# A graph network on one core: GpSimd's gather loop in runs of 14 batches, with a full wait at the start of each run

**Trace summary.** One profiled execution on the slowest core, in us unless ns is written; L12 is line 12 of the kernel. 1 busy time (PEld: TensorE's weight loads), 2 busy tenths in 40 slices (PEclk: granted clock), 3 DMA queues, 4 the chain that ended last, 5 costly groups with the idle time before them and its releaser, 6 DMA issues.

```text
span 5011.1 us, 21845 instructions
## 1 busy us (share of the span) xinstructions
PE 485.4 (10%) x2377; PEld 339.6 (7%) x2377; DVE 2854.2 (57%) x4386; ACT 2109.5 (42%) x2140; POOL 3416.0 (68%) x3610
## 2 busy tenths in 40 slices
PE   4510000000000000000029700000000000000007
PEld 3300000000000000000017500000000000000004
DVE  7728888888888888888868622222222222222223
ACT  3404444444444444444437644443344433443432
POOL 4676666666666666666644377777777777777766
PEclk8755555555555555555559955555555555555558
DMA  9995555555555555555536433333333333333334
GB/s 361 379 336 192 203 189 194 201 189 197 203 184 200 198 187 202 195 189 202 191 102 131 101 102 103 102 102 110 102 102 102 102 108 105 102 102 102 102 101 140
DMA packets 235482, 816.45 MB, mean 163 GB/s; under 512 B 67005, under 2 KB 93789, under 8 KB 185242
## 3 DMA queue, kind: packets, MB, share of 16 engines
q0 software_dynamic: 143232, 344.58, 24.4%
q1 hardware_dynamic: 77464, 457.58, 23.9%
q10 hardware_dynamic: 14722, 13.70, 0.8%
HBM read 455.00 MB, written 354.21 MB: 161 GB/s over the span
## 4 chain that ended last, share of the span: by engine, by line
POOL 29%; DVE 19%; issue 17%; DVEq 10%; DMA 8%; ACT 8%; PE 5%; ACTq 3%; SPq 0%; POOLq 0%
POOL arena L635 28%; DMA q_edges<-arena 7%; DVE arena L1743 5%; DVE ps L1727 5%; DVEq L1769 4%; ACT ps L1047 4%; DVE ps L1623 3%; ACTq L1066 2%; DVEq L1710 2%; PE ps L1314 2%; PE ps L1303 2%; ACT arena L1042 2%; ACT arena L1081 1%; DVEq L1772 1%; DVEq L1775 1%
## 5 line engine op out<-in xcount | busy, mean ns | idle before, releaser
L635 POOL DMA_INDIRECT arena<-kv_tab,idx x1568 | 1486.6, 948 | 681.6 <-issue 580.5
L635 POOL DMA_INDIRECT arena<-h_tab,idx x1568 | 1483.3, 946 | 520.9 <-issue 497.5
L1920 DVE SCALAR_TENSOR_TENSOR ps<-arena,keep,ps 128x128 f32<-128x128 f32 x97 | 42.5, 438 | 1490.0 <-ACT ps L1185 1490.0
L1081 ACT COPY arena<-arena 128x1024 f32<-128x1024 f32 x196 | 360.3, 1934 | 797.2 <-DVE arena L1743 797.2
L1185 ACT COPY ps<-arena 128x2048 f32<-128x2048 f32 x97 | 348.0, 3587 | 771.7 <-DMA arena<-h_tab,idx 771.7
L1198 ACT COPY arena<-arena 128x2048 f32<-128x2048 f32 x97 | 354.2, 3652 | 402.3 <-DVE arena L1927 402.3
L1623 DVE TENSOR_TENSOR_SCAN ps<-arena,ps 128x256 f32<-128x256 f32 (+2 forms) x584 | 503.0, 861 | 0.3
L1743 DVE TENSOR_TENSOR_SCAN arena<-arena,ps 128x1024 f32<-128x1024 f32 x196 | 445.7, 2274 | 7.5 <-issue 0.4
L1927 DVE TENSOR_TENSOR_SCAN arena<-arena,ps 128x1024 f32<-128x1024 f32 x194 | 433.1, 2274 | 7.5 <-issue 0.4
L1047 ACT COPY ps<-arena 128x1024 f32<-128x1024 f32 x196 | 361.3, 1876 | 10.2 <-DMA arena<-q_edges 4.1
L635 POOL DMA_INDIRECT arena<-states,node_idx x196 | 192.3, 981 | 115.2 <-issue 64.6
(11 more groups left out here) (249 smaller groups left out, 2448.6 us busy)
## 6 DMA issues: line engine op xcount, KB each, us to landing
states<-arena SPq DMA_DIRECT2D x98, 1152.0 KB, 5.4
q_edges<-arena SPq DMA_DIRECT2D x98, 1024.0 KB, 6.3
arena<-q_edges SPq DMA_DIRECT2D x98, 1024.0 KB, 7.8
states<-arena SPq DMA_DIRECT2D x98, 1024.0 KB, 4.1
arena<-kv_tab,idx POOLq DMA_INDIRECT x1568, 2.8
arena<-h_tab,idx POOLq DMA_INDIRECT x1568, 2.5
kv_tab<-arena ACTq DMA_DIRECT2D x14, 896.0 KB, 11.9
arena<-kv_tab SPq DMA_DIRECT2D x14, 448.0 KB, 5.2
```

The lines of the kernel that those rows point to most:

```text
L635: pool.indirect_dma_start(to, None, tab, bass.IndirectOffsetOnAxis(ap=at, axis=0)).then_inc(done, 16)
L1081: done = nc.scalar.copy(stb[k][:, :, half * HF:(half + 1) * HF].rearrange("p b f -> p f b"), sums_flat[:, half * HF * B:(half + 1) * HF * ...
```

**Starting point.**

| | us |
|---|---|
| median of 3 runs | 5011.85 |
| lowest and highest | 5010.54 and 5015.76 |
| profiled execution, its own time | 5012.73 |
| its span in the trace | 5011.1 |
| GpSimd busy | 3416.0 (68% of the span) |
| VectorE busy | 2854.2 (57%) |
| ScalarE busy | 2109.5 (42%) |
| gathers from `h_tab`, first and last start | 2862.1 and 4845.8 |

**Reference program.**

```python
h = jnp.maximum(_layernorm(x, axis=-1), 0.0)
x = x + _L1_gnn_ref(h, src, dst, ...)

def _L1_gnn_ref(feat, src, dst, eps, W1, b1, W2, b2):
    msgs = feat[src]
    neigh = jax.ops.segment_sum(msgs, dst, num_segments=feat.shape[0])
    h = (1.0 + eps[0]) * feat + neigh
    h = jax.nn.relu(h @ W1 + b1)
    return h @ W2 + b2
```

**Patch.** The loop of GpSimd in the neighbour sum goes over runs of 14 batches instead of pairs, so its body is written out 14 times, and the first run stands ahead of the loop. The first batch of each later run waits until all n batches before it have been turned, the others until n - 1 have. The other engines keep their loops over pairs.

```diff
+RUN = 14
+assert BATCHES % RUN == 0 and RUN % 2 == 0
...
-            def batch_d(i, first):
-
-                for k in range(2):
-                    n = i * 2 + k
+            def run_d(i, first):
+
+                for m in range(RUN):
+                    n, k = i * RUN + m, m % 2
                     pool.wait_ge(idx1_set, n + 1)
-                    if not first:
-                        pool.wait_ge(rows_turned, n - 1)
+                    if not (first and m < 2):
+                        pool.wait_ge(rows_turned, n if m == 0 else n - 1)
                     settle(pool)
                     for b in range(B):
                         gather(rows[k][:, b, :], h2_tab, idx[k][:, b:b + 1], rows_in[k])
-            repeat(pool, BPAIRS, batch_d)
+            repeat(pool, BATCHES // RUN, run_d)
```

**Forecast.** The prediction took GpSimd's gathers to bound the neighbour sum, one every 1.25 us. Six full waits at 5.0 to 6.9 us each, 30 to 41 us in all, came on top of the kernel's time: 5046 us, range 5037 to 5058.

**After the run.** The edit cost 0.7% of the run time.

The changed kernel takes 5049.49 us (median of 8 runs, 5046.18 to 5050.99) where the kernel before takes 5013.52 us beside it: 36 us more, a ratio of 1.007 with a 95% interval of 1.0059 to 1.0081. It is slower, by less than one per cent but clear of the noise.

A forecast was written before the change was run, and what follows sets the result against it.

The forecast's parts named there:

- GpSimd sets the pace of the stage, so its waits count in full: Neighbour sum: GpSimd starts a gather every 1.25 us; six waits cost 30 to 41 us in all, with no slack absorbing it.
- A full wait is landing 2.54, turn 3.59, and the signal, less the 1.25 us until the next gather would start: First batch of each later run: 4.9 us lost before the signal's time, 5.0 to 6.9 us a wait with it.
- The time from the signal to the gather lies between 0.12 and about 2 us: Signal to GpSimd's first gather, added at each full wait: 0.12 us in one place of the last stage, about 2 in another.
- Fewer jumps back bring nothing: GpSimd's loop in the neighbour sum: removing 42 of 48 jumps back gives nothing, since gaps at pair borders are 0.30 us.
- The longer body may cost a microsecond or so at each jump back: GpSimd's loop in the neighbour sum: the longer body may add a microsecond or so each time it jumps back.
- Every 112 gathers GpSimd stalls about 1.75 us beyond its usual 0.30, and these 13 stalls stay, because a gather is then still in flight: Neighbour sum: 13 stalls of about 1.75 us expected to stay, as the run's first gather is still in flight.
- The way in which the kernel would have ended not slower: Neighbour sum: emptied queue spares 13 stalls (23 us), waits cost only 30: 5019 us; faster 0.03, within 0.2% 0.06.

**Why the prediction was right.**

The prediction was 5046 us in a range of 5037 to 5058, slower. Measured were 5049.49 us, 36 over the kernel before. The main cause of the loss is the six full waits, at each of which GpSimd stands still until its last gather has landed and ScalarE has turned it. With the same runs of 14 batches and only the full wait taken out the kernel took 5011.65 us, a ratio of 0.9999 (0.9990 to 1.0009) to the kernel before; with a full wait at each of 48 pairs it took 5283.1 us, 5.67 us of idle time a wait; and with six it loses 34.16 us of idle time, 5.69 each, of the 34.85 us by which the stage grew.

- *GpSimd sets the pace of the stage, so its waits count in full.* Right. One gather starts every 1.25 us, the stage is 1568 of them, and the stage grew by 34.85 us where the six waits added 34.16. ScalarE is busy 40% of the stage and VectorE 24%, but they can't use the rest to catch up, since they work on rows that aren't there yet.
- *A full wait is landing 2.54, turn 3.59, and the signal, less the 1.25 us until the next gather would start.* Right: 2.49 + 3.59 + 0.79 - 1.25 = 5.62 us at batch 14. With a wait for the landing alone, and not for the turn, the kernel took 5025.51 us, and the six idle times were 2.4 us instead of 6.0: the difference is the turn. The Trainium skill, page DMA: Bandwidth & Descriptors, section Anatomy of one DMA — SWDGE (gpsimd) path, gives a DMA issued by GpSimd a fixed cost of about 2.0 us and adds its bytes at 436 GB/s, and puts most of the fixed part down to the receipt of the last write. For the 64 KB of a gather that is an estimate of 2.15 us; the median here from issue to landing is 2.5 us, so the trace has it 0.35 us longer.
- *The time from the signal to the gather lies between 0.12 and about 2 us.* Right as a range, and in part by luck. This term was the widest, and it measured 0.79 to 0.81 us. The lower bound came from two events that happened to follow each other closely, with GpSimd in its usual rhythm (0.30 us idle), so nothing had been waited for there. The upper one fits the first gather of the last stage, which starts at 4870.16, 1.98 us behind an instruction of VectorE that waited for the same transfer. Counted with the one scatter between them, that gather is the 112th after the last stall of the stage, so the next stall was due there; whether the 2 us hold part of it is not shown. The forecast took about the middle of the two, 5.7 us a wait, and 5.69 was measured; as neither reading had measured this path, that closeness is luck.
- *Fewer jumps back bring nothing.* Right: without the full waits, long body and short body differ by 0.01%, with an interval of 0.1% either way.
- *The longer body may cost a microsecond or so at each jump back.* Wrong, if small: without the full waits the first gather of every run starts 0.30 us behind the end of the one before it, as any other.
- *Every 112 gathers GpSimd stalls about 1.75 us beyond its usual 0.30, and these 13 stalls stay, because a gather is then still in flight.* They stayed, and the six behind the waits grew by 0.13 us each. The reason given for it failed. In a kernel without the full wait, in which GpSimd instead waited right ahead of six of the stalls until its last gather had landed, the idle times there rose from 2.1 to 5.05 us, and it took 5032.27 us where the kernel before took 5014.24 (one run each). The stall doesn't end sooner when nothing is in flight. The way in which the kernel would have ended not slower, an emptied queue that spares all 13 stalls, therefore did not exist; besides, only six of the 13 stand behind a full wait.

**What to carry to other kernels.**

Where one engine issues transfers in an even rhythm and is the one that sets the pace, a wait for everything issued so far costs the whole path from the last issue to the consumer's end, less one pitch, every time: here 2.5 us for the landing, 3.6 for ScalarE's turn and 0.8 from its signal to the next gather, less 1.25. A wait one buffer behind costs nothing, because the 20 us of a batch cover that path. Such a price can be read ahead of time where the stage drains at its end: there the last gather and its consumer stand in the timeline with nothing between them. The time from the signal to the next issue doesn't show there; it has to be read at a place where the engine really waited.

**What the runs showed of the hardware that was not expected.**

Every 112 gathers of 128 rows GpSimd idles 2.0 to 2.3 us instead of 0.30, 13 times in 1568, at the same gathers in every kernel here; this is some 24 us of a 1984 us stage. The places are the same whether the loop's body holds 2 batches or 14. The first layer's gather loop, from `kv_tab`, has such stalls too: in the kernel before there are 12 of 2.25 us, again 112 gathers apart, the first of them ahead of the gather at 677.61 us and the next ahead of the one at 832.92. An empty queue makes the stall no shorter: with a wait for the landing right ahead of six of them, the idle time there was 5.05 us instead of 2.1. What GpSimd does in that time is open.

From the end of ScalarE's turn to the start of the gather that waited for it, it takes 0.79 to 0.81 us, although the gathers themselves follow each other with 0.30 us between them. Where GpSimd waited for the landing alone, its gather started 0.77 to 0.79 us behind the turn that the same landing released.
